# First attention stage: another order of its instructions, and products on constants between its early steps

## The diff under test

The interleaved by-query products go to banks 4 and 5 or 0 and 1, so that the two banks of a step are neighbours, and VectorE takes both maxima in one instruction; the third batch's projection moves from bank 4 to bank 2. Step -9 to step 1 each begin with products on constants (two each up to step -1, then six, then three), into bank 3 or T = 7, which nobody reads. From step 0 on, in the two steps of a batch in which the second by-query head begins a new block of turned keys, the by-key products are issued ahead of it. The turn at the first step of a batch is issued ahead of the turn of the outputs. The fifth batch's projection comes one step earlier, and so does its elu.

```diff
--- before.py
+++ after.py
@@ -1964,7 +1964,7 @@
 
 
     def project_bank(b):
-        return {1: 5, 2: 4, 3: VB}.get(b, T)
+        return {1: 5, 2: 2, 3: VB}.get(b, T)
 
     def stack_bank(b, v):
         return (T, 2)[v % 2] if b < 2 else T
@@ -1984,11 +1984,12 @@
         return [(i + 1, 2 * u + j) for j in range(2)] if 0 <= i + 1 < BATCH else [None, None]
 
     PAIRED = range(-STEPS, 0)
+    HEATED = {**{n: 2 for n in range(-STEPS - 1, 0)}, 0: 6, 1: 3}
 
     def query_bank(b, h):
 
         n = (b * H0 + h) // 2 - STEPS - LEAD
-        return bank[(3, 5)[h % 2]] if n in PAIRED and n % 2 == 0 else bank[h % 2]
+        return bank[(4 if n in PAIRED and n % 2 == 0 else 0) + h % 2]
 
     def second_order(b, h):
 
@@ -2019,7 +2020,7 @@
     def project_step(n):
 
         i, u = place(n)
-        return i + 4 if 4 <= i + 4 < BATCH and u == (7 if i == 0 else 6) else None
+        return i + 4 if 4 <= i + 4 < BATCH and u == 6 else None
 
     def tokens_step(n):
 
@@ -2247,7 +2248,8 @@
 
         def scores(b, u, second):
             m = b * STEPS + u
-            if second:
+            behind = second and second[1] % (2 * HG) == 1
+            if second and not behind:
                 place_for_query(*second, second_order(*second))
                 by_query(*second, 0)
             if u % 2 == 0:
@@ -2255,11 +2257,13 @@
             if m >= 2:
                 pe.wait_ge(p_ready, m - 1)
             for t in range(2):
-                if second and t:
+                if second and t and not behind:
                     by_query(*second, 1)
                 for j in range(2):
                     last = by_key(b, u, j, t)
             last.then_inc(s2_done, 1)
+            if behind:
+                scores_by_query(*second, second_order(*second))
 
         def values(m):
             b, g = m // GROUPS, m % GROUPS
@@ -2294,11 +2298,15 @@
             release[i] = (ln.xnT_ready, q + 1)
 
         some = core.tri[:, :].unsqueeze(1).to_broadcast([P, 4, P])
-        for _ in range(10):
-            pe.matmul(bank[3], core.ones[:, :], some, start=True, stop=True)
+
+        def warm(i, count):
+            claim(i)
+            for _ in range(count):
+                pe.matmul(bank[i], core.ones[:, :], some, start=True, stop=True)
+
+        warm(3, 10)
         ln.turn_quarter(pe, 0)
-        for _ in range(2):
-            pe.matmul(bank[3], core.ones[:, :], some, start=True, stop=True)
+        warm(3, 2)
         project(0)
         project(1)
         values_and_convolution(0, (0, 1))
@@ -2309,6 +2317,8 @@
         for n in range(FIRST, END):
             i, u = place(n)
             due = units(n)
+            if n in HEATED:
+                warm(T if n >= 0 else 3, HEATED[n])
             if 0 <= n < BATCH * STEPS:
                 if n < 2:
                     for j in (2, 3) if n == 0 else (4, 5):
@@ -2318,13 +2328,15 @@
                 scores(i, u, due[1])
             if n in PAIRED:
                 if n == PAIRED.start:
-                    claim(3)
+                    claim(4)
                     claim(5)
                 scores_by_query_paired(*due[0])
             elif due[0]:
                 scores_by_query(*due[0], first_order(*due[0]))
             if group_of(n, 3) is not None:
                 values(group_of(n, 3))
+            if u == 0 and turned_at(n) and n >= 0:
+                turn_stack(*turned_at(n))
             if group_of(n, 4) is not None:
                 turn_out(group_of(n, 4))
             if u == 5 and inside(i + 1):
@@ -2332,7 +2344,7 @@
             if value_step(n):
                 b, t = value_step(n)
                 values_and_convolution(b, (t,))
-            if turned_at(n) and n >= 0:
+            if u and turned_at(n) and n >= 0:
                 turn_stack(*turned_at(n))
             if project_step(n):
                 project(project_step(n))
@@ -2459,6 +2471,15 @@
             dve.tensor_reduce(negmax[:, :, h], query_bank(b, h).rearrange("p (t n) -> p t n", n=SEQ), AX.X, ALU.max,
                               negate=True).then_inc(max_done, 1)
 
+        def paired_maxima(b, h):
+            dve.wait_ge(s1_done, H0 * b + h + 2)
+            if h == 0 and b:
+                dve.wait_ge(parts_ready, b)
+            i = 4 if ((b * H0 + h) // 2 - STEPS - LEAD) % 2 == 0 else 0
+            dve.tensor_reduce(negmax[:, :, h:h + 2].rearrange("p t j -> p j t"),
+                              core.psum[:, i:i + 2, :].rearrange("p j (t n) -> p j t n", n=SEQ), AX.X, ALU.max,
+                              negate=True).then_inc(max_done, 2)
+
         def split_maxima(b):
             dve.wait_ge(max_done, H0 * (b + 1))
             if b:
@@ -2521,7 +2542,9 @@
                 dve.sem_inc(guessed, 1)
             if u == 5 and inside(i + 1):
                 split_maxima(i + 1)
-            if due[0] and n < 0:
+            if n in PAIRED:
+                paired_maxima(*due[0])
+            elif due[0] and n < 0:
                 maximum(*due[0], H0 * due[0][0] + due[0][1])
             elif due[0]:
                 maximum(*due[1], second_order(*due[1]))
@@ -2532,13 +2555,11 @@
                 add_half(*value_step(n - 1))
             if n in (-6, 0):
                 elus((-6, 0).index(n) + 2)
-            if n == 8:
-                elus(4)
-            if n > 8 and project_step(n - 1):
+            if project_step(n - 1):
                 elus(project_step(n - 1))
             if group_of(n, 4) is not None:
                 finish(group_of(n, 4))
-            if due[1] and n < 0:
+            if due[1] and n < PAIRED.start:
                 maximum(*due[1], H0 * due[1][0] + due[1][1])
 
     return dict(sync=sync, gpsimd=gpsimd, tensor=tensor, scalar=scalar, vector=vector)
```

## The program it belongs to

```python
x = x + _L0_attn_ref(_layernorm(x, axis=-1), w_qkv, b_qkv, w_lepe, b_lepe)

def _L0_attn_ref(x, w_qkv, b_qkv, w_lepe, b_lepe):      # b, n, c = 8, 256, 128; 16 heads of 8
    scale = 1.0 / np.sqrt(D)
    qkv = (x @ w_qkv.T + b_qkv).reshape(b, n, 3, H, D).transpose(2, 0, 3, 1, 4)
    q, k, v = (qkv[0], qkv[1], qkv[2])
    q = _apply_rope(jax.nn.elu(q) + 1.0, sin, cos)
    k = _apply_rope(jax.nn.elu(k) + 1.0, sin, cos)
    attn = jax.nn.softmax(jnp.einsum('bhnd,bhmd->bhnm', q, k) * scale, axis=-1)
    attn_out = jnp.einsum('bhnm,bhmd->bhnd', attn, v).transpose(0, 2, 1, 3).reshape(b, n, c)
    lepe = conv_general_dilated(v_conv, w_lepe, window_strides=(1,), padding=((1, 1),), feature_group_count=c)
    return attn_out + lepe.transpose(0, 2, 1) + b_lepe
```

## The kernel as it stood

| | us |
|---|---|
| median of 3 runs (lowest, highest) | 995.65 (993.63, 1002.97) |
| profiled execution: its own time, its span | 1004.14, 1002.4 |
| TensorE busy, of the span | 852.5 (85%) |
| VectorE, ScalarE, GpSimd busy | 721.0, 547.9, 299.4 |
| mean granted clock of TensorE | 0.903 |

### One profiled run, no edit

The page is one execution under the profiler, slowest core; times in us unless marked ns, Lnnn a source line. Parts: engine busy times, 40 slices in busy tenths (PEclk is TensorE's granted clock), DMA queues, the critical chain, the costliest instruction groups (busy, mean ns, idle before and its releaser), DMA issues.

```text
span 1002.4 us, 23097 instructions
## 1 busy us (share of the span) xinstructions
PE 852.5 (85%) x7244; PEld 637.4 (64%) x7244; DVE 721.0 (72%) x2591; ACT 547.9 (55%) x1498; POOL 299.4 (30%) x423
## 2 busy tenths in 40 slices
PE   5899987899995899975999188999999998659992
PEld 4457854466553457754899165677767766548992
DVE  7757888457765866886867658877787788478665
ACT  4232043467775413113568338877887888435663
POOL 2033124743301001305777280001000000057772
PEclk9999996579998799995999679999999999959996
DMA  9208951111303503116362246544646462073314
GB/s 250 64 0 295 387 191 44 44 44 45 89 4 88 159 1 101 42 30 196 86 181 64 91 147 190 169 148 133 184 132 185 127 191 86 10 213 92 106 46 132
DMA packets 135459, 120.00 MB, mean 120 GB/s; under 512 B 11011, under 2 KB 115739, under 8 KB 135348
## 3 DMA queue, kind: packets, MB, share of 16 engines
q1 hardware_dynamic: 130804, 110.09, 36.6%
q0 software_dynamic: 4544, 8.54, 2.5%
HBM read 67.45 MB, written 51.80 MB: 119 GB/s over the span
## 4 chain that ended last, share of the span: by engine, by line
PE 60%; DVE 14%; ACT 13%; issue 5%; SPq 3%; DMA 3%; DVEq 1%; POOL 0%; POOLq 0%; ACTq 0%
PE psum L1613 6%; PE psum L1527 5%; PE psum L967 4%; PE psum L976 4%; PE psum L2277 4%; PE psum L2825 3%; ACT a_L L2955 3%; PE psum L2205 3%; ACT a_L L2953 3%; PE psum L2874 3%; PE psum L2861 2%; PE psum L741 2%; PE psum L1553 2%; ACT a_PT L2964 2%; PE psum L2169 2%
## 5 line engine op out<-in xcount | busy, mean ns | idle before, releaser
L2459 DVE TENSOR_REDUCE a_negmax<-psum 128x2 f32<-128x512 f32 x128 | 83.0, 686 | 43.4 <-PE psum L2205 40.3
L2405 ACT ACTIVATE a_PT<-psum 128x1024 f32<-128x1024 f32 x64 | 64.9, 1020 | 14.7 <-PE psum L2214 14.3
L2955 ACT ACTIVATE a_L<-a_L,a_least 128x256 f32<-128x256 f32 x128 | 63.3, 495 | 0.0
L2825 PE MATMUL psum<-a_KT,a_Q 64*128 64x128 f32 (+1 forms) x512 | 57.7, 342 | 3.4 <-DVE a_least L3015 1.4
L1025 ACT ACTIVATE g_hT<-psum,g_wt 128x128 f32<-128x128 f32 x156 | 44.5, 368 | 24.7 <-PE psum L967 24.7
L2953 ACT ACTIVATE a_L<-a_L,a_least 128x128 f32<-128x128 f32 x128 | 50.6, 395 | 10.7 <-DVE a_least L3015 9.8
L1025 ACT ACTIVATE f_hT<-psum,f_wt 128x128 f32<-128x128 f32 x156 | 44.5, 368 | 20.8 <-PE psum L967 20.8
L3013 DVE CUSTOM_DVE_ANT_0 a_L<-psum,a_X 128x128 f32<-128x128 f32 x128 | 36.6, 286 | 25.0 <-PE psum L2825 24.9
L3015 DVE CUSTOM_DVE_ANT_0 a_L<-psum,a_X 128x256 f32<-128x256 f32 x128 | 53.7, 420 | 0.0
L2964 ACT ACTIVATE a_PT<-psum 128x768 f32<-128x768 f32 x64 | 51.1, 799 | 1.7 <-PE psum L2841 0.9
L163 POOL MEMSET g_logit<- 128x128 f32 x1 | 0.2, 204 | 171.2 <-DVEq L3092 171.2
(11 more groups left out here) (588 smaller groups left out, 2518.4 us busy)
## 6 DMA issues: line engine op xcount, KB each, us to landing
z<-a_G SPq DMA_DIRECT2D x32, 512.0 KB, 3.6
a_X<-z SPq DMA_DIRECT2D x16, 1024.0 KB, 6.6
f_slots_dram<-empty SPq DMA_DIRECT2D x1, 8910.0 KB, 29.7
g_slots_dram<-empty SPq DMA_DIRECT2D x1, 8910.0 KB, 52.3
a_X<-z SPq DMA_DIRECT2D x16, 512.0 KB, 4.0
f_wgu<-in_gate_up SPq DMA_DIRECT2D x16, 384.0 KB, 6.4
z<-pad SPq DMA_DIRECT2D x6, 1024.0 KB, 5.3
g_wgu<-in_gate_up SPq DMA_DIRECT2D x16, 384.0 KB, 6.2
```

The costliest lines, as they stand in the source:

```text
L2459: dve.tensor_reduce(negmax[:, :, h], query_bank(b, h).rearrange("p (t n) -> p t n", n=SEQ), AX.X, ALU.max, negate=True).then_inc(max_done, 1)
L2825: last = pe.matmul(out, Q[rows, at, b % 2, queries], KT[rows, at, b % 2, keys], start=True, stop=True)
L2955: act.activation(pr[:, o, P:3 * P], L[:, o, P:3 * P], ACT.Exp, bias=least[:, o, 1:2], scale=-1.0, accum_out=sums[:, o, 1:2]).then_inc(p_re ...
```

## On the chip

New time over old: 0.9946, so faster.

The changed kernel takes 990.9 us as the median of 20 runs (987.19 to 995.65), the kernel before 994.36 of 20 (991.15 to 1003.7); the ratio is 0.9946, with a 95% interval of 0.9923 to 0.9969. It is faster, by half a per cent; 979 us, and so 15 us less, had been forecast.

The account below looks back on a forecast made before the run. TensorE, at half clock early in the first attention, was taken to bound the stage. Gains of about 10.8, 9.9, 3 and 2 us made some 25 at best; with GpSimd taking some back, 17 was taken: 979 us, range 969 to 993.

Parts of the forecast that it names:

- its own largest terms: First attention: TensorE's excess time at the 0.50 clock, 10.8 us from 175.70 to 198.46 and 9.9 us from 198.46 to 272.08.
- fill TensorE's idle time and cost perhaps 1 us: Paired steps of the first attention: VectorE's maxima set the pace, so 27 products on constants cost perhaps 1 us.
- 0.30 us each at most: Price of each of the 27 products on constants, read from an early pair in the profile.
- the way to the slower side that the forecast named: Clock falls anyway, products run at 1.2 GHz ahead of paired products VectorE waits for; near 1000 us; slower by over 1% 0.05.
- They should keep the clock at 1.00, or raise it again by step 1: First attention: the products on constants should hold TensorE's granted clock at 1.00 or restore it by step 1.
- 10.8 and 9.9 us of excess: First attention: six steps took 22.76 us instead of 11.9, the next 32 took 73.62 instead of 63.7.
- The 3 us that the sum counted ahead of step 3: First attention before 175.70 us: 3 us counted towards the gain of some 25 at best.
- 2 for the moved turns: By-key products and the turn issued earlier remove TensorE's waits on ScalarE's copies, about half a microsecond per batch, 2 us.
- GpSimd's 3 us: Ninth step: TensorE would come near 184 and wait some 3 us for GpSimd's stack of batch 3, ending at 190.38.

## Afterwards

### Why the prediction was wrong

**The main cause of the outcome.** The gain is that of one moved instruction group which the forecast's sum did not hold at all: the fifth batch's projection, issued at step 6 of the first attention instead of 7, with its elu at step 7 instead of 8. In the kernel before TensorE waits 1.59 us at step 8 for that elu and 0.69 us behind it for ScalarE's copy, and the clock then falls once more (0.96 over steps 9 to 33, or 0.86 in the execution of the page, against 1.00). With this move undone alone, in the changed kernel without its products on constants, the time goes from 987.84 to 998.82 us. The three kernels that project late all show the wait at step 8 (1.34 to 1.97 us) and take 994.3 us or more; the four that project early do not show it and take 987.47 to 990.9. With this move beside the banks and the joint maxima, and nothing else of the change, the kernel takes 989.07 us, a ratio of 0.9934; the banks and the joint maxima are in each of these kernels but the one before, so what they do alone is not shown. The products on constants then take about 3 us of the gain back: without them the changed kernel takes 987.84 us, with them 990.9, and the way to step 3 is 42.39 us without and 45.50 with them, while everything behind step 3 is the same. That 990.9 lies inside the range of 969 to 993 is luck: it came by a term that the sum did not have, while its own largest terms failed.

**The products "fill TensorE's idle time and cost perhaps 1 us": failed.** They cost 3.1 us ahead of step 3 (1.7 in the trace with eight products more, where the clock fell later and rose sooner). In the paired steps, in which VectorE takes two heads' maxima at a time, VectorE does not set the pace throughout: behind the products it waits for TensorE, 1.13 and 0.82 us while the clock is still at 1.00, and some 1.6 us are lost there. Where the maxima are split and turned, the chain goes from VectorE over TensorE and ScalarE back to TensorE; the clock falls in these waits (1.27 and 0.46 us), and from there the products run at 1.2 GHz ahead of the paired products that VectorE waits for (2.46 and 1.39 us, against 1.81 and 0.54 without products); this takes most of the rest. "0.30 us each at most" was the price at the full clock; a pair took 1.06 us there. So the way to the slower side that the forecast named, products at 1.2 GHz ahead of paired products, did come in part, but cost a few microseconds and not the way to 1000.

**"They should keep the clock at 1.00, or raise it again by step 1": half right, and worth nothing in this trace.** The clock did rise during the six products at step 0. But at steps 2 and 3 TensorE waits 0.95 and 1.50 us for VectorE, which computes the statistics of later tiles there, and the clock is back at 0.50 until the end of the projection of step 6. From the product on values of step 3 to that of step 9 it takes 19.04 us with the products and 19.04 without. Eight products more in those two waits held the clock at 1.00, and the steps took 13.77 us: so the excess was a gain to be had inside the stage, at the place that the change left bare; of the stage's 5.8 us (168.44 against 174.20) the timed medians show 3.4.

**The size of the excess: mis-sized.** The forecast read 10.8 and 9.9 us of excess over the full-clock pace from the execution of the page, which took 1004.14 us beside a median of 995.65 of the runs shown with it. Another execution of the same kernel (992.29 us) has 19.87 us for steps 3 to 9, an excess of 7.9 over the 11.95 of full pace, and 53.08 for steps 9 to 33, an excess of 5.3 over 47.8; the page's execution has 57.68 there. Its stage is 7.5 us shorter. The Trainium skill, page "TensorE: Matmul & The Clock Gate", section "What's actually happening", says that the point at which the clock changes differs between runs of one kernel; these two executions agree, with clock means of 0.57 and 0.76 in steps 3 to 9. Against the shorter one, the changed kernel gains 0.8 and 2.3 us in those two stretches. The 3 us that the sum counted ahead of step 3 are a loss of 2.4.

**"2 for the moved turns": failed.** At the full clock the by-key products ahead and the early turn bring 0.4 us in 24 steps (50.78 us against 51.17 with the projection early alone). In steps 3 to 9 the trace with them is 2.1 us longer (19.04 against 16.94), with the clock at 0.60 against 0.75. The timed runs, 987.84 against 989.07 us, with intervals of 0.9901 to 0.9947 and 0.9906 to 0.9963, do not tell the two apart.

**GpSimd's 3 us: not reached.** Step 9 came at 64.5 us of the stage and GpSimd was ready. Where it came at 57.9, with eight products more, TensorE waited 0.40 us for the stack.

**Open.** With by-key products and the turn ahead but the projection late, the kernel is 4 us slower than the kernel before (998.82 against 994.33 us, timed side by side). Its trace shows a wait for the elu of 1.97 us instead of 1.59 and 1.4 us more behind step 33 than with the projection early, where the clock falls once more; whether these falls come in every execution was not tried. Of the 11 us that undoing the projection's move costs, the traces of the first attention show 7.8 (178.81 against 171.06); the rest is not explained. How often the products keep the clock is open too: the changed kernel's timed runs took 987.19 to 988.85 us where the granted clock of the whole run was 0.927 or 0.928 (six of twenty) and 989.86 to 995.65 where it was 0.917 to 0.921, and the execution that was traced (991.12) is one of the latter. Each way through the stage here is one execution, and the clock differs between executions, so splits of a microsecond are firm only where the timed runs bear them out.

### What to carry to other kernels

Compare the page's own time with the median before pricing anything on it: when they differ by as much as the gain that is sought, the stretch to be changed may hold that difference. Look for the one wait behind which the clock falls (here an elu that a projection one step earlier makes ready) and move the work that ends it; here this added no instruction. Products on constants are worth a trial only up to the last wait before the engine is steadily busy. Ahead of work that others wait for they were work on the path here, at 1.2 GHz where the clock had fallen, and the clock that was lost again by step 3 had given nothing. Even in the waits they won little: the kernel with eight more took 987.47 us, the one with none 987.84.

### What the hardware showed

From 176.96 to 192.00 us of the changed kernel TensorE was counted as busy for 14.35 of 15.04 us and its granted clock stayed at 0.50. In the kernel with the projection early alone and no products, it rose from 0.50 in nearly the same steps, some 8 us behind step 3 (mean of steps 3 to 9 0.75 against 0.60). Behind waits of 0.95 and 1.50 us within 3 us of each other, and none longer, the clock fell from 1.00 to 0.50; with products in these waits, of which 0.69 and 0.32 us were left, it stayed at 1.00. The mean clock of a stretch is no measure of its time either: the way to step 3 had 0.88 and 45.50 us with the products, 0.74 and 42.39 us without.
